# A four-layer graph network: normalization, ranks and sums moved from VectorE to ScalarE and TensorE

## What was changed

`norm_stats` and `norm_apply` of VectorE are split. VectorE sums a row and scales the sum; ScalarE squares `x` less the mean, tile by tile, with a running sum, and takes the root; VectorE makes the reciprocal and a shift; ScalarE applies scale, shift and ReLU, tile by tile. ScalarE also weighs the sorted ranks (7 ranks x 8 tiles of 64 elements) and the 13 wide ranks. TensorE sums the wide ranks (`sum_wide`) and, in one bank, the wide rows, the own rows and the weighed ranks, two tiles to a product and turned at the same time (`turned_sums`). The features of the first tile of a pair lie in partitions 0 to 63, those of the second in 64 to 127, so `w1_sb` is held twice. VectorE's order changes too: `degrees` and the `norm0` sum stand behind `propagate(b, "v1")`, the two-layer product is added before the row lists, and all four normalizations are begun early and scaled later.

```diff
-            def deviation(name, g):
-                act.wait_ge(var_ready, NORM[name, g] + 1)
-                act.activation(s_std, s_var, ACT.Sqrt, bias=eps_col[:, :], scale=1.0 / C).then_inc(std_ready, 1)
+            def norm_spread(name, g):
+                _, less_mean, var, std, _, _ = stat_of(name)
+                act.wait_ge(mean_ready, NORM[name, g] + 1)
+                for t in range(T):
+                    last = act.activation(square[:, t * C:(t + 1) * C], x[g % 4][:, t * C:(t + 1) * C], ACT.Square,
+                                          bias=less_mean[:, t:t + 1], accum_out=var[:, t:t + 1])
+                last.then_inc(squared, 1)
+                act.wait_ge(squared, NORM[name, g] + 1)
+                act.activation(std, var, ACT.Sqrt, bias=eps_col[:, :], scale=1.0 / C).then_inc(std_ready, 1)
+
+            def norm_apply(name, g, to, ready):
+                _, _, _, _, rstd, shift = stat_of(name)
+                act.wait_ge(rstd_ready, APPLY[name, g] + 1)
+                for t in range(T):
+                    last = act.activation(to[:, t, :], x[g % 4][:, t * C:(t + 1) * C], ACT.Relu,
+                                          bias=shift[:, t:t + 1], scale=rstd[:, t:t + 1])
+                last.then_inc(ready, 1)
+
+            def weigh(g, first, last):
+                par = g % 2
+                act.wait_ge(sorted_ready, g + 1)
+                for t in range(first, last):
+                    for s, wire in RANKS:
+                        value = slots[:, slot_of(par, s), t * C:(t + 1) * C]
+                        wire = SLOTS - 1 - wire if par else wire
+                        done = act.activation(value, value, ACT.Copy, scale=weight[par][:, t, wire:wire + 1])
+                    done.then_inc(weighed, 1)
+
+            def weigh_wide(g):
+                par = g % 2
+                act.wait_ge(merged_ready, g + 1)
+                w = weight[par][:, T:COLS, :].rearrange("p a r -> p (a r)")
+                for r in wide_ranks(par):
+                    done = act.activation(merged[:, r, :], merged[:, r, :], ACT.Copy, scale=w[:, r:r + 1])
+                done.then_inc(wide_weighed, 1)
 ...
@@ -501,24 +547,33 @@
                     halves("h0", b, columns_t[:, :])
                 casts(0, 1)
                 if b is not None:
-                    deviation("norm1", b)
+                    norm_spread("norm1", b)
+                    from_tr("select", b, select_t[b % 3][:, :], tr_bank("select", b)[:, :].bitcast(bf16), PAD)
                 casts(1, 2)
                 if b is not None:
-                    from_tr("select", b, select_t[b % 3][:, :], tr_bank("select", b)[:, :].bitcast(bf16), PAD)
+                    norm_apply("norm1", b, h_rows[:, :, 0:C], h1_ready)
                     halves("h1", b, h1_t[:, :])
-                casts(2, 6)
+                casts(2, 5)
+                if c is not None:
+                    weigh(c, 0, 4)
                 if b is not None:
                     half_of("v1", b, 0, columns_t[:, :])
-                casts(6, 7)
+                if c is not None:
+                    weigh(c, 4, 6)
                 if b is not None:
                     half_of("v1", b, 1, columns_t[:, :])
-                casts(7, 8)
+                if c is not None:
+                    weigh_wide(c)
+                    weigh(c, 6, 8)
+                casts(5, 8)
                 if n is not None:
                     degree_roots(n)
                 if b is not None:
                     halves("v2", b, columns_t[:, :])
-                if c is not None:
-                    halves("agg", c, columns_t[0:C, :])
+                if n is not None:
+                    norm_spread("norm0", n)
+                if c is not None:
+                    from_tr("agg", c, columns_t[:, HALF:N], tr_bank("agg", c)[:, :])
                     hidden(c, 0)
                 if b is not None:
                     half_of("v3", b, 0, columns_t[:, :])
@@ -527,17 +582,18 @@
                 if b is not None:
                     half_of("v3", b, 1, columns_t[:, :])
                 if c is not None:
-                    deviation("norm3", c)
-                if b is not None:
-                    deviation("norm2", b)
-                if c is not None:
-                    half_of("h3", c, 0, columns_t[:, :])
-                if b is not None:
+                    norm_spread("norm3", c)
+                if b is not None:
+                    norm_spread("norm2", b)
+                if c is not None:
+                    norm_apply("norm3", c, z, z_ready)
+                if b is not None:
+                    norm_apply("norm2", b, tiles(h2[b % 2]), h2_ready)
                     own_rows(b)
-                if c is not None:
-                    half_of("h3", c, 1, columns_t[:, :])
                 if n is not None:
-                    deviation("norm0", n)
+                    norm_apply("norm0", n, y, y_ready)
+                if c is not None:
+                    halves("h3", c, columns_t[:, :])
 ...
@@ -687,21 +743,42 @@
                                             start=False, stop=(j % (T // 2) == T // 2 - 1))
                 last.then_inc(key_full, 1)
 
-            def spread_wide(g):
+            def sum_wide(g):
+                pe.wait_ge(wide_weighed, g + 1)
+                misc_turn("wide", g)
+                ranks_of = wide_ranks(g % 2)
+                for r in ranks_of[::WIDE_SUMS]:
+                    n = min(WIDE_SUMS, ranks_of[-1] + 1 - r)
+                    last = nc.tensor.matmul(ps_misc[:, 0:n * C], ident_f[:, :], merged[:, r:r + n, :],
+                                            start=(r == ranks_of[0]), stop=(r + n > ranks_of[-1]))
+                last.then_inc(misc_full, 1)
+
+            def turned_sums(g):
+                par = g % 2
                 pe.wait_ge(wide_summed, g + 1)
-                misc_turn("spread", g)
-                for t in range(T):
-                    for k in range(3):
-                        last = nc.tensor.matmul(ps_misc[:, t * C:(t + 1) * C],
-                                                select_t[g % 3][:, t * P:(t + 1) * P], parts_w[:, k, :],
-                                                start=(k == 0), stop=(k == 2))
-                last.then_inc(misc_full, 1)
+                tr_turn("agg", g)
+                bank = tr_bank("agg", g)
+                spread = select_t[g % 3][:, :].rearrange("p (u i n) -> p u i n", i=2, n=P)
+                for k in range(3):
+                    for i in range(2):
+                        nc.tensor.matmul(bank[:, :], parts_w[:, k, (1 - i) * C:(3 - i) * C], spread[:, :, i, :],
+                                         start=(k == 0 and i == 0), stop=False)
+                for u in range(T // 2):
+                    two = slice(2 * u * C, (2 * u + 2) * C)
+                    dst = bank[:, u * P:(u + 1) * P]
+                    nc.tensor.matmul(dst, h2[par][:, two], ident_f[:, :], start=False, stop=False)
+                    pe.wait_ge(weighed, g * T + 2 * u + 2)
+                    for s, wire in RANKS:
+                        last = nc.tensor.matmul(dst, slots[:, slot_of(par, s), two], ident_f[:, :],
+                                                start=False, stop=(u == T // 2 - 1 and wire == SLOTS - 1))
+                last.then_inc(tr_full, 1)
 
 ...
+                pe.wait_ge(tr_free, TR["agg", g] + 1)
                 settle(pe)
-                nc.tensor.matmul(ps_misc[:, :], w1_sb[:, :], columns_t[0:C, i * HALF:(i + 1) * HALF],
+                rows = slice(i * C, (i + 1) * C)
+                nc.tensor.matmul(ps_misc[:, :], w1_sb[rows, :], columns_t[rows, HALF:N],
 ...
@@ -805,16 +882,17 @@
                         turned_half("v1", b, i, y_mid, low, begun=True)
                     loop_rows("v1", b)
                     turned_back("v1", "v1", b, both_ident, False)
-                if c is not None:
-                    spread_wide(c)
                 if b is not None:
                     own_weights("v2", b, DEPTH - 2)
+                if c is not None:
+                    sum_wide(c)
+                if b is not None:
                     for i in range(2):
                         turned_half("v2", b, i, y_mid, low, begun=True)
                     loop_rows("v2", b)
                     turned_back("v2", "v2", b, both_ident, False)
                 if c is not None:
-                    transpose_features("agg", c, lambda t: agg[:, t, :], C)
+                    turned_sums(c)
                 if b is not None:
                     own_weights("v3", b, DEPTH - 3)
                 if c is not None:
@@ -826,6 +904,9 @@
                 if b is not None:
                     turned_half("v3", b, 1, y_mid, low, begun=True)
                     loop_rows("v3", b)
+                if c is not None:
+                    mlp_rows(c)
+                if b is not None:
                     pe.wait_ge(dropped_ready, b + 1)
```

(161 more changed lines are left out.)

31 lines of the change are left out of this document (16 added, 15 removed).

## The program it belongs to

```python
h = jnp.maximum(_layernorm(x, axis=-1), 0.0)
x = x + _L0_gnn_ref(h, adj, L0_gnn_kernel)      # relu(D^-1/2 (A+I) D^-1/2 (h W))
h = jnp.maximum(_layernorm(x, axis=-1), 0.0)
x = x + _L1_gnn_ref(h, adj, L1_gnn_W, L1_gnn_b) # h, Gh, GGh, GGGh side by side, times W.T, plus b
h = jnp.maximum(_layernorm(x, axis=-1), 0.0)
x = x + _L2_gnn_ref(h, adj, nodemask, ...)      # below
h = jnp.maximum(_layernorm(x, axis=-1), 0.0)
x = x + _L3_gnn_ref(h, adj, L3_gnn_weight, L3_gnn_bias)   # A (h W) + b
```

```python
agg = sum(wt * (sorted[lo] * (1 - frac) + sorted[hi] * frac) for each (tau, wt))
out = x + agg
h = relu(out @ W1 + b1)
y = (h @ W2 + b2) * mask
```

## The kernel as it stood

| | before |
|---|---|
| time, median of 3 runs | 2100.24 us (2092.29 to 2120.54) |
| time of the profiled execution | 2088.03 us |
| its span | 2086.3 us |
| busy PE, DVE, ACT, POOL | 1425.4, 1626.2, 461.7, 1341.3 us |
| busy DVE, ACT, PE in the stretch from 1200 to 1320 us | 102.64, 28.63, 88.64 us |
| granted TensorE clock in that stretch | 0.80 |
| one gather on POOL (x1152), and the issue gaps between them | 1154 ns; 346.2 us in 1136 gaps |
| reading ScalarE's accumulator after an instruction that sums | 188 ns |

### One profiled run, no edit

How to read it: one execution, slowest core, us unless ns; L and a number is a source line. 1 busy time by engine, 2 the same in 40 slices (tenths; PEclk the granted TensorE clock), 3 DMA queues, 4 the chain that set the end, 5 groups by cost and what they waited for, 6 DMA issues and landing times.

```text
span 2086.3 us, 24365 instructions
## 1 busy us (share of the span) xinstructions
PE 1425.4 (68%) x8997; PEld 810.5 (39%) x8997; DVE 1626.2 (78%) x2443; ACT 461.7 (22%) x756; POOL 1341.3 (64%) x1196
## 2 busy tenths in 40 slices
PE   2968588685868868586877868586876868683404
PEld 1444334343434534344443434343443434441202
DVE  1363887879798887989798788979888788979454
ACT  3222222213122222213122221312222221210000
POOL 2027775867767585876767586776767587676720
PEclk9888778787887868798887868788887868786555
DMA  3113433333232333324233333323333342112220
GB/s 116 61 47 80 72 64 48 88 38 86 37 72 64 53 83 45 92 25 93 46 62 75 49 87 47 89 26 71 65 63 74 45 93 27 23 24 29 30 12 5
DMA packets 106610, 120.13 MB, mean 58 GB/s; under 512 B 71486, under 2 KB 71614, under 8 KB 106430
## 3 DMA queue, kind: packets, MB, share of 16 engines
q0 software_dynamic: 36864, 37.82, 17.9%
q1 hardware_dynamic: 69566, 79.98, 12.2%
HBM read 109.27 MB, written 8.45 MB: 56 GB/s over the span
## 4 chain that ended last, share of the span: by engine, by line
DVE 55%; PE 23%; issue 9%; POOL 8%; ACT 3%; DMA 1%; DVEq 1%; POOLq 0%; SPq 0%; ACTq 0%
PE ps_tr L596 8%; POOL slots L403 7%; DVE lists L1181 5%; DVE slots L1001 5%; DVE slots L1000 4%; PE ps_tr L604 4%; DVE slots L1083 3%; PE ps_misc L775 2%; DVE slots L1008 2%; DVE slots L1009 2%; DVE xc L977 2%; DVE stat L976 2%; DVE stat L979 2%; PE ps_misc L704 2%; PE ps_tr L585 2%
## 5 line engine op out<-in xcount | busy, mean ns | idle before, releaser
L403 POOL DMA_INDIRECT slots<-h_rows,row_no x1152 | 1329.5, 1154 | 655.8 <-issue 346.2
L596 PE MATMUL ps_tr<-adj_t,y_mid 128*128 128x512 bf16 x1024 | 283.9, 421 | 93.1 <-DVEq L994 72.2
L448 ACT ACTIVATE columns_t<-ps_tr 128x512 f32<-128x512 f32 (+1 forms) x192 | 112.9, 595 | 744.8 <-PE ps_tr L604 554.8
L1181 DVE MAX8 lists<-ps_key 128x8 f16<-128x1024 f32 x128 | 157.8, 1233 | 80.9 <-PE ps_key L685 68.7
L596 PEld LDWEIGHTS ps_tr<-adj_t,y_mid 128*128 128x128 bf16 x1024 | 99.0, 105 | 290.1 <-issue 219.7
L472 ACT ACTIVATE adj_n<-adj_f 128x1024 f16<-128x1024 f32 x128 | 134.4, 1050 | 155.4 <-PE ps_key L649 79.3
L681 PE MATMUL ps_key<-select_t,dropped 128*128 128x512 bf16 x256 | 97.0, 468 | 76.1 <-DVEq L1113 73.3
L578 PE MATMUL ps_tr<-ident_f,h 128*65 128x128 f32 x128 | 29.7, 406 | 169.0 <-DVEq L1282 168.8
L604 PE MATMUL ps_tr<-adj_t,low 128*64 128x512 bf16 x1024 | 144.8, 407 | 0.0
L465 ACT ACTIVATE stat<-stat,eps_col 128x8 f32<-128x8 f32 x64 | 19.2, 300 | 508.7 <-DVEq L980 508.7
L585 PE MATMUL ps_tr<-h_t,w_l_sb 65*128 65x512 f32 x192 | 126.5, 794 | 3.4 <-ACT columns_t L448 3.4
(11 more groups left out here) (210 smaller groups left out, 2452.4 us busy)
## 6 DMA issues: line engine op xcount, KB each, us to landing
adj_f<-in_adj SPq DMA_DIRECT2D x128, 512.0 KB, 4.7
slots<-h_rows,row_no POOLq DMA_INDIRECT x1152, 3.1
x<-in_x SPq DMA_DIRECT2D x16, 256.0 KB, 3.2
h_rows<-h SPq DMA_DIRECT2D x16, 256.0 KB, 3.0
out<-x SPq DMA_DIRECT2D x16, 256.0 KB, 2.7
xc<-in_L_gnn_W SPq DMA_DIRECT2D x1, 64.0 KB
w_sb<-in_L_gnn_W SPq DMA_DIRECT2D x2, 32.0 KB
h_rows<-zeros SPq DMA_DIRECT2D x2, 32.0 KB, 1.5
```

What stands on the lines that cost most here:

```text
L403: pool.indirect_dma_start(out=slots[:, slot_of(par, s), t * C:(t + 1) * C], out_offset=None, in_=table[par][:, :], in_offset=bass.Indirect ...
L448: act.activation(dst, view, ACT.Copy, scale=scale).then_inc(tr_free, 1)
L596: nc.tensor.matmul(dst[:, :], top_halves(pair_of)[:, j, :], adj_t[g % 3][:, columns[j]], start=(j == 0 and not begun), stop=False)
L1181: step(v.max(out=lists[:, t * SLOTS:(t + 1) * SLOTS], in_=read_key(f"row{t}", g)))
```

## Measured

Change in run time: +0.76%.

The kernel after takes 2116.84 us in the median of 23 runs (2112.46 to 2121.78). The kernel before, timed beside it, takes 2100.24 us (2089.55 to 2123.32). The ratio is 1.0076, with a 95% interval from 1.0055 to 1.0097: a small but clear loss of 0.8%, about 17 us.

A forecast was written before the change was run, and what follows sets the result against it. VectorE was taken to bound the 119.3 us turn, busy some 103 us; a turn 2.5 to 3 us shorter over 17 turns saves some 45 to 50 us, giving 2052 us, range 1990 to 2110.

The forecast's parts named there:

- the price of the sums: On TensorE between the second and third propagation, the turned sums were predicted to cost about 9 us a turn.
- VectorE loses 21 us a turn: On VectorE, normalization passes, weighing, rank sums and most of the wide sum leave, 1.5 us comes in: 21 us less.
- ScalarE gains 34 us, TensorE 8 us: Per turn, ScalarE gets 69 weighings and 64 normalization pieces at 0.21 us, about 34 us; TensorE's products add about 8 us.
- The sums cost TensorE about 9 us between two propagations, and the two-layer product is ready 3 us sooner, 91 us into the turn for 94: Between second and third propagation, turned sums take about 9 us on TensorE; VectorE waits for the product, at 91 us.
- Behind the product stand all row lists, two normalizations and the last product, and the turn ends after 116 to 117 us: After the two-layer product, this remaining work leads to a turn of 116 to 117 us, 2.5 to 3 us less.
- Most of the 21 us is not on the path: Of VectorE's 21 us saved per turn, most was said not to shorten the path; the turn falls 2.5 to 3 us.
- The strongest other side: On ScalarE, pieces at 0.3 us delay two propagations' evictions 3 us each, about 2140 us; slower had chance 0.12.

## Afterwards

### Why the prediction was wrong

**The main cause.** Two changes of opposite effect came together, and the moved sums ate up what the moved normalizations gave. With the weighing and the sums moved to ScalarE and TensorE, and the normalizations and the order of the row lists as before, the kernel took 2221.8 us, 6.2% over the kernel before (ratio 1.0616). With the normalizations moved and the two-layer product ahead of the row lists, but the sums on VectorE, it took 1971.5 us, 5.6% under it (ratio 0.9439). With both it took 2116.8 us (ratio 1.0076); the product of the two ratios is 1.0020. The loss lies in one stretch, from the first propagation of layer 1 to the two-layer product, and it is the same in both orders of the row lists: 49.9 us before and 59.4 us with the sums moved, 41.5 us with the normalizations moved and 51.1 us with both. That is 9.5 to 9.6 us a turn.

**How 10 us came from a lighter VectorE.** Before, VectorE weighed and summed for 9.4 us while TensorE computed the second propagation beside it. After, TensorE sums for 10.2 us, and its program has a place for them only between the second and the third propagation: about the same time, but now in a row with the propagations. Leaving out 24 of the 28 rank products gave 5.1 us a turn back for the 5.4 us that they last (2034.9 us). Ahead of that stands ScalarE's in-order program, with 9.8 us of weighing and three casts between the first propagation and the second one's evictions. Leaving out 60 of the 69 weighings gave 5.2 us a turn back (2033.7 us). Leaving out both gave 159 us, where the two alone sum to 165 (1957.5 us), so they stand in series. The stretch then takes 40.3 us with the new order of casts and degrees, no longer than the 41.5 us with the sums on VectorE and their old order, so those shifts alone are not the loss; beside the full work their share is not known. That VectorE was 17 points less busy (78% to 61%) changed nothing in this stretch: it waited.

**Where the forecast itself failed.** The prediction had the price of the sums about right, and the two-layer product came 3 us sooner, as it said. It failed behind the product, where it let the stretch stay as long as it was. That stretch, up to the next sort, grew by 4.1 us a turn, from 30.75 to 34.84 us. Over 16 turns 4.1 us are some 65 us, about the distance between the 2052 us that were forecast and the 2116.8 us that were measured.

**Point by point.**

- *VectorE loses 21 us a turn.* Right: 21.1 us.
- *ScalarE gains 34 us, TensorE 8 us.* Near: 37.5 and 6.1 us. The weighings, estimated at 0.21 us from the slope of two copies, start every 0.24 us (14 in 3.33 us) and last 0.335 us each; a piece with both a scale and a bias per row lasts 0.426 us. The Trainium skill, "ScalarE: Activation LUTs", section "What ACT_TABLE_LOAD costs", has the rule: 186 ns plus 0.833 ns an element, about 93 ns more for each operand of one value per partition, and an overlap of about 93 ns from one to the next. By it a weighing of 64 elements lasts an estimated 332 ns and starts every 239 ns, and a piece with two such operands lasts 425 ns. This trace agrees, with 335 ns, 0.24 us and 426 ns.
- *The sums cost TensorE about 9 us between two propagations, and the two-layer product is ready 3 us sooner, 91 us into the turn for 94.* Right: 10.2 us, and 3.1 us sooner (front and middle together are 85.1 us, for 88.2 us before). Counted from VectorE's first instruction of the turn, as the prediction does, it is 91.5 us for 94.8 in one traced turn of each kernel.
- *Behind the product stand all row lists, two normalizations and the last product, and the turn ends after 116 to 117 us.* This step failed, and the forecast with it. It took that stretch to be as long as before, about 25 us from the product to the end of VectorE's program for the turn. In one traced turn of each kernel it was 24.5 us before and 28.8 us after; measured on to the next sort it grew by the 4.1 us. Three row lists, the output of layer 1 and the wide lists, with which VectorE used to fill its wait for the product, now stand behind it, and the split of `z` starts 15.2 us after the addition, where it was 6.9 us. In the traced turn TensorE then has one short product in 5.3 us and otherwise waits for VectorE, at last for its third row list. From 11.8 us behind the addition on it has 13.4 us of row keys and of the last propagation in a row, and VectorE's last row list waits for the end of them. Putting the last two row keys ahead of that propagation took 1.8 us off the tail and 7 us off the run (2109.7 us), so their order is a part of it at most. The clock has little part in it: the 5.7 us with the first three of these row keys ran at a granted clock of 0.50 in four of seven turns and at 0.64 to 0.75 in three, and the stretch took 34.4 to 35.1 us in all of them. The moved normalizations with the old order of the row lists were not run, so what the new order alone costs beside them stays open. So the turn grew by 1.0 us instead of falling by 2.5 to 3.
- *Most of the 21 us is not on the path.* Wrong as a sentence on both parts together. The share of the normalizations was on it: moved, with the two-layer product ahead of the row lists, they gave 119 us, 7.4 us a turn for 9.6 us of VectorE's time, and beside the moved sums they still gave 105 us. The share of the sums was on VectorE's path as well, but what replaced it was longer. The prediction netted the two and saw neither.
- *The strongest other side: evictions held behind ScalarE's pieces, 2140 us.* The mechanism was there and the direction right. It was mis-sized in the piece (0.24 us for the assumed 0.3), and it was only half of the loss, beside TensorE's sums.

What stays open is the cast of the last adjacency tile. It waits 2.2 us of ScalarE's time for its load, in front of the root, since three casts were put behind the weighings and only two tiles fit in the ring; no kernel with the weighings kept and another place for the casts was run.

### What to carry to other kernels

Work that one engine does while another computes is free in a way that its busy time doesn't show; moved onto the engine that was working beside it, it comes into line. Before work is moved off the busiest engine, put it at its new place in the in-order program and read what stands behind it there: 14 us of small pieces on a ScalarE that was 22% busy cost 5 us a turn. Work that filled a wait is no longer free when the wait ends sooner: here it came to stand behind the product, and that stretch grew by 4 us. And price the parts of a change one by one: here one part gave 119 us and the other took 131, and the sum looked like nothing.

### What the runs showed of the hardware beyond that

After an idle stretch in the middle of a turn TensorE came back at the lower of its two clock levels. In the kernel with the sums back and the squares ahead of the eviction, this is each stretch's busy time (PE, PEld, DVE, ACT, POOL), granted clock, DMA share and GB/s:

```profile
1002.90:1007.70 4.80, 1.03 (x8) 0.80 (x8) 4.23 (x6) 3.52 (x19) 3.67 (x4) 0.72 0.19 27
1007.70:1011.50 3.80, 3.73 (x5) 1.19 (x5) 3.59 (x11) 0.50 (x2) 2.89 (x4) 0.50 0.19 22
1011.50:1017.00 5.50, 5.50 (x11) 1.52 (x10) 3.62 (x12) 0.69 (x1) 3.98 (x6) 0.50 0.23 27
1017.00:1026.00 9.00, 9.00 (x47) 4.22 (x47) 0.00 (x0) 1.88 (x3) 6.87 (x8) 0.91 0.24 26
```

TensorE was busy for 1.03 us of 4.8; then it worked without a pause at a granted clock of 0.50, which is 1.2 GHz, for over 9 us of trace, and its four wide float32 products took 3.78 us, where they take 1.81 us in the kernel after. The Trainium skill, "TensorE: Matmul & The Clock Gate", section "Part 1: The HAM clock gate (the "warmup" mystery)", says that the throttled level is the default and that activity releases it. The rows agree: the granted clock is 0.50 behind the pause and 0.91 from 1017 us on.

With the squares moved behind the evictions, the pause before these products was 0.24 us for 3.7 us; one of 1.2 us, a little earlier, stands in both kernels. The low level did not go with it in every turn. Of seven turns four still ran them at it, as here at a granted clock of 0.54, and three at the full one:

```profile
968.40:973.80 5.40, 5.36 (x7) 1.49 (x8) 5.05 (x9) 0.47 (x1) 4.07 (x5) 0.54 0.15 26
```

From the first of the four products to the addition of the two-layer product it took 18.1 us with the pause, in every turn, and 13.1 us in the three turns at the full level, 16.4 or 18.0 in the others, 15.2 us in the mean. So of the 6.1 us by which the turn fell, about 3.5 us are the wait itself and about 2.9 us the clock: a wait of 3.5 us on ScalarE cost not quite twice itself. Over the whole run mending its place gave 84 us.
